# An expert's rows are learnt by 16 matmuls of 30 columns (place modulo 128, facts by row tile) instead of 80 of 6 columns

## The chip, the cores and the metric

The kernel runs on one core of one Trainium2 chip. The metric is the device time of a whole execution in microseconds (us), as the median of several runs. A time per stretch or per instruction comes from one profiled execution.

## The reference, cut to what matters

The program has three blocks on x of 2 x 1024 tokens of 256 numbers: a mixture-of-experts feed-forward (ffn "a"), attention, and the same feed-forward again (ffn "b"), each on normalised rows and added to x. The change is in the feed-forward, which runs twice. Each token takes its two best experts of 8. An expert has CAP = 640 places; the tokens that chose it get the places 0, 1, 2, ... in order, and what is past 640 is dropped.

```python
probs = softmax(xr @ Wg); gate_vals, expert_idx = top_k(probs, 2)
oh = one_hot(expert_idx.reshape(-1), E)
pos = sum((cumsum(oh, axis=0) - 1) * oh, axis=1)      # place in the expert
kept = pos < C
dispatch_mask = full((E, C), sentinel).at[flat_e, where(kept, pos, C)].set(slot, mode='drop')
dispatched = xr[dispatch_mask.reshape(-1) % S].reshape(E, C, d)
h = relu(einsum('ecd,edf->ecf', dispatched, w1))       # d = 256, f = 1024
expert_out = einsum('ecf,efd->ecd', h, w2)
out = einsum('ks,ksm->sm', combine_weights, rerouted)  # back to the tokens, weighted
```

## The kernel before, in words

`ffn` (called twice, tags a and b) first normalises the 16 token tiles of 128 tokens, turns them, and computes the gate (TensorE L335, L342). VectorE then finds the two best experts of each token, and two matmuls (L358, L359) count how many tokens before this one chose the same expert. From that VectorE makes `place` (L620, L621): for each token and each pair of expert and token tile the place within the expert, or -1 where the token did not choose it.

**Learning the rows of an expert.** The kernel must turn "token has place p" into "place p holds token i, with this weight". `make_takes` (VectorE, L631) compares, for each of 16 token tiles, a row of the numbers 0 to 639 with the tokens' places: `takes[:, t, :]` is a 128 x 640 matrix of ones and zeros (bf16). `facts` holds six bf16 numbers for each token, expert and tile: one, the token's index in two parts, its weight in three parts. TensorE multiplies: for each of 5 row tiles (128 places) and 16 token tiles one matmul with a 128 x 128 slice of `takes` as weights and 6 columns of `facts` as the moving side (L391), 80 matmuls for an expert, added up in the PSUM bank `learn`. ScalarE copies `learn` to `learnt` (L516), and VectorE's `find_rows` (L637 to L650) and `add_weights` (L654) make the row numbers and scales of it.

**Using them.** GpSimd's queue issues five indirect DMAs (`gather`, L303), one for each row tile, which fetch an expert's rows from the normalised tokens in HBM to `xe`. TensorE turns them (`turn_rows`, L406), ScalarE and VectorE split them into a high and a low part (L509, L694), TensorE does the product with w1 (`up_product`, L422: 8 parts f of 12 matmuls of 320 columns), ScalarE and VectorE do the relu and split (L526, L702), TensorE the product with w2 (`down_tile`, L442, five tiles of 24 matmuls), ScalarE copies (L535), and GpSimd adds to the result in HBM by five indirect DMAs (L314).

**Order.** Everything is written out by hand, in one loop over experts on each engine. On TensorE an expert's step is: `down_tile` of the expert before, tile 0; `turn_rows` 0; tile 1; `turn_rows` 1; tile 2; `turn_rows` 2; tiles 3 and 4; then `up_product`. Within it the next expert's learning is laid behind the parts f = 1, 2, 3:

```python
        LEARN_AFTER = {1: (0, 1), 2: (2, 3), 3: (4,)}
        LEARNT = 4
```

so 32, 32 and 16 of the 80 matmuls. After part f = 4 (LEARNT) ScalarE copies `learnt`, VectorE runs `make_current` (it waits until the adds of the expert before the last have landed) and `find_rows`, and GpSimd gathers. In the step that does the product of expert e with w1, VectorE makes the `takes` of expert e + 1 between the splits of the turned rows (`rest_rows` 0, 1, 2), 8 tiles ahead of split 1 and 8 ahead of split 2; `learn_ok` tells it that the old ones have been read.

**The start.** Expert 0 has nothing to hide behind. `learn_first` learns the three index facts with 80 matmuls of 3 columns as each of the 16 takes is made (L370), behind a matmul with zeros that opens the bank (L365). ScalarE copies (L546), `find_rows(0)` lets the gathers start, VectorE works out the weights (L669 to L684), and 80 more matmuls of 3 columns learn these (L379). Then VectorE makes the takes of expert 1, five tiles ahead of the first `rest_rows` (L694) and five ahead of the second; TensorE's second `turn_rows` waits for the first `rest_rows`.

Of the kernel before, what the change touches and what calls it, by code (L numbers as in the profile page):

```python
# [7 lines left out]
F32 = mybir.dt.float32  # L8
F32R = mybir.dt.float32r
BF16 = mybir.dt.bfloat16  # L10
# [6 lines left out]
P = 128  # L17
# [15 lines left out]
FACTS, ROWFACTS = 6, 3  # L33
LNG = 4
# [43 lines left out]
def ffn(nc, X, x_dram, Wg, w1, w2, xn_dram, acc, consts, out_dram, tag):  # L78
# [11 lines left out]
    with ExitStack() as ctx:  # L90
# [17 lines left out]
        slot_iota = sb("slot_iota", [P, CAP], F16)  # L108
        zeros = sb("zeros", [P, ROWTILES * FACTS], BF16)
# [27 lines left out]
        place = sb("place", [P, ET], F32)  # L137
        weighted = sb("weighted", [P, TOPK, TILES, EXPERTS], F32)
# [4 lines left out]
        takes = sb("takes", [P, TILES, CAP], BF16)  # L143
        learnt = sb("learnt", [P, ROWTILES, FACTS], F32)
# [45 lines left out]
        s_facts = sem("s_facts")  # L190
        s_first = sem("s_first")
        s_firstout = sem("s_firstout")
        takes_ok = sem("takes_ok")
        learn_ok = sem("learn_ok")
# [44 lines left out]
        LEARN_AFTER = {1: (0, 1), 2: (2, 3), 3: (4,)}  # L239
# [10 lines left out]
        def _(sp):  # L250
# [11 lines left out]
            for dst, src in ((before[:, :], consts["before"]), (onesb[:, :], consts["onesb"]),  # L262
                             (iota[:, :, :], consts["iota"]), (restart[:, :], consts["restart"]),
                             (slot_iota[:, :], consts["slot_iota"]), (spare[:, :], consts["spare"]),
                             (zeros[:, :], consts["zeros"])):
# [63 lines left out]
        def _(pe):  # L329
# [30 lines left out]

            def learn_first():

                pe.matmul(learn[:, 0:ROWTILES * FACTS], before[:, :], zeros[:, :], start=True, stop=False,  # L365
                          skip_group_check=True)
                for t in range(TILES):
                    pe.wait_ge(takes_ok, t + 1)
                    for r in range(ROWTILES):
                        mm = pe.matmul(learn[:, r * FACTS:r * FACTS + ROWFACTS], takes[:, t, r * P:(r + 1) * P],  # L370
                                       facts[:, 0, t, 0:ROWFACTS], start=False, stop=(t == TILES - 1),
                                       skip_group_check=True)
                mm.then_inc(s_first, 1)
                pe.wait_ge(s_facts, 1)

                pe.wait_ge(s_firstout, 1)
                for r in range(ROWTILES):
                    for t in range(TILES):
                        mm = pe.matmul(learn[:, r * FACTS + ROWFACTS:(r + 1) * FACTS],  # L379
                                       takes[:, t, r * P:(r + 1) * P], facts[:, 0, t, ROWFACTS:FACTS],  # L380
                                       start=(t == 0), stop=(t == TILES - 1))
                mm.then_inc(learn_ok, 1)

            def learn_rows(e, r):

                if r == 0:
                    pe.wait_ge(takes_ok, TILES * (e + 1))

                    wait(pe, learnt_ok, e)
# [1287 lines left out]
```

## Time and profile before

| | us |
|---|---|
| median of 3 runs | 1073.27 |
| the runs | 1070.84, 1073.27, 1075.65 |
| span of the profiled execution | 1069.0 |
| TensorE matmul busy in it | 923.4 |
| VectorE busy | 641.3 |
| ScalarE busy | 493.5 |
| GpSimd busy | 236.3 |

For the profiled execution there is the span, from its first to its last instruction; what lies around it is not recorded by itself. It is 4.3 us under the median of the runs and 1.8 us under the fastest of them. Engines in rows: PE is TensorE's matmuls, PEld its weight loads (they overlap matmuls), DVE VectorE, ACT ScalarE, POOL GpSimd; an L with a number is the line. Matmuls are pipelined: the duration of one (some 165 ns for a small one) says little, the distance from start to start says what it costs. ffn "a" goes from the start to about 319 us, attention to about 741 us, ffn "b" from there to the end.

### The profile page before, as it was taken

How to read it: one execution, taken by the hardware profiler on the slowest of the kernel's cores; microseconds unless marked ns; L12 is line 12 of the kernel's file. 1: busy time of each engine (PE TensorE's matmuls, PEld its weight loads, DVE VectorE, ACT ScalarE, POOL GpSimd, SP SyncE). 2: the span in 40 equal slices, each digit the busy share in tenths (PEclk: the TensorE clock that was granted, in tenths of full speed). 3: DMA queues.
4: the chain of work that ended last, by engine and by line, in shares of the span. 5: the costliest groups of instructions: out<-in, count | busy, mean ns of one | idle time of the engine just before them, and what ended most of it. 6: DMA issues, size and time to landing. Idle time of an engine off the chain costs nothing. (4 is left out here: it accounts for less than half of the span.)

```text
span 1069.0 us, 22853 instructions
## 1 busy us (share of the span) xinstructions
PE 923.4 (86%) x7726; PEld 724.2 (68%) x7726; DVE 641.3 (60%) x1736; ACT 493.5 (46%) x1123; POOL 236.3 (22%) x198
## 2 busy tenths in 40 slices
PE   6599999999983848979999999877879999999994
PEld 6489999999982632333444344326769999999994
DVE  6765566655424768757777777307765755567540
ACT  6144344543433430545656666663524454444540
POOL 0133343433420450000000000000014333443322
PEclk9999999999995875889999999998569999999997
DMA  9232454324417168950000000001804433544324
GB/s 330 98 92 49 116 128 117 86 62 118 89 21 208 38 148 110 124 115 2 0 1 1 0 0 1 1 1 26 299 26 124 118 79 68 123 123 118 78 26 104
DMA packets 60607, 90.04 MB, mean 84 GB/s; under 512 B 7793, under 2 KB 53105, under 8 KB 59953
## 3 DMA queue, kind: packets, MB, share of 16 engines
q1 hardware_dynamic: 45200, 68.43, 23.2%
q0 software_dynamic: 15360, 20.98, 11.6%
q8 instruction: 30, 0.49, 0.2%
q14 instruction: 17, 0.13, 0.0%
HBM read 67.90 MB, written 26.21 MB: 88 GB/s over the span
## 5 line engine op out<-in xcount | busy, mean ns | idle before, releaser
L1406 ACT ACTIVATE a_probs<-a_score 128x512 f32<-128x512 f32 (+3 forms) x384 | 174.1, 490 | 134.6 <-PE a_score L1312 102.1
L1421 DVE TENSOR_REDUCE a_piecemax<-a_mscore 128x1 f32<-128x512 f32 (+3 forms) x384 | 193.4, 551 | 64.1 <-PE a_mscore L1297 33.4
L1293 PE MATMUL a_mscore<-kt,qt 104*128 (+3 forms) x384 | 129.8, 357 | 19.6 <-SPq L1238 15.2
L1309 PE MATMUL a_score<-qt,kt 104*128 (+3 forms) x384 | 127.8, 339 | 16.8 <-ACT a_probs L1406 7.1
L702 DVE SCALAR_TENSOR_TENSOR hlo_a<-up_a,hhi_a 128x320 fp32r<-128x320 f32 x128 | 62.1, 490 | 85.5 <-ACT hhi_a L526 84.7
L702 DVE SCALAR_TENSOR_TENSOR hlo_b<-up_b,hhi_b 128x320 fp32r<-128x320 f32 x128 | 62.1, 490 | 85.3 <-ACT hhi_b L526 84.6
L1309 PEld LDWEIGHTS a_score<-qt,kt 104*128 (+1 forms) x384 | 37.1, 97 | 108.4 <-ACT a_probs L1406 54.6
L442 PE MATMUL down_a<-w2hi_a,hhi_a 128*128 128x256 f32 x320 | 92.2, 288 | 0.0
L442 PE MATMUL down_b<-w2hi_b,hhi_b 128*128 128x256 f32 x320 | 92.2, 288 | 0.0
L442 PE MATMUL down_b<-w2hi_b,hlo_b 128*128 128x256 f32 x320 | 90.5, 283 | 0.0
L442 PE MATMUL down_a<-w2hi_a,hlo_a 128*128 128x256 f32 x320 | 90.5, 283 | 0.0
L442 PE MATMUL down_a<-w2lo_a,hhi_a 128*128 128x256 f32 x320 | 90.5, 283 | 0.0
L442 PE MATMUL down_b<-w2lo_b,hhi_b 128*128 128x256 f32 x320 | 90.5, 283 | 0.0
L526 ACT ACTIVATE hhi_a<-up_a 128x320 fp32r<-128x320 f32 x128 | 56.0, 437 | 59.6 <-PE up_a L422 56.3
L526 ACT ACTIVATE hhi_b<-up_b 128x320 fp32r<-128x320 f32 x128 | 56.0, 437 | 59.5 <-PE up_b L422 55.7
L422 PE MATMUL up_a<-xthi_a,w1hi_a 128*128 128x320 f32 x256 | 82.2, 321 | 1.3 <-DVE xtlo_a L694 1.3
L422 PE MATMUL up_b<-xthi_b,w1hi_b 128*128 128x320 f32 x256 | 82.1, 321 | 1.3 <-DVE xtlo_b L694 1.3
L1329 PE MATMUL a_oT<-a_probs,a_vg 128*32 128x512 f32 (+3 forms) x768 | 82.7, 504 | 0.0
L303 POOL DMA_INDIRECT xe_b<-normalised,row_in_b x40 | 39.4, 985 | 188.3 <-DVE nrow_out_b L650 178.5
L314 POOL DMA_INDIRECT accumulated<-ysb_a,row_out_a x40 | 62.6, 1565 | 79.7 <-ACT ysb_a L535 74.8
L314 POOL DMA_INDIRECT accumulated<-ysb_b,row_out_b x40 | 62.7, 1568 | 79.0 <-ACT ysb_b L535 74.2
L422 PE MATMUL up_a<-xtlo_a,w1hi_a 128*128 128x320 f32 x256 | 80.2, 313 | 0.0
(266 smaller groups left out, 2216.0 us busy)
## 6 DMA issues: line engine op xcount, KB each, us to landing
w1raw_a<-in_L_ffn_w SPq DMA_DIRECT2D x8, 1024.0 KB, 6.5
w2raw_a<-in_L_ffn_w SPq DMA_DIRECT2D x8, 1024.0 KB, 5.7
w1raw_b<-in_L_ffn_w SPq DMA_DIRECT2D x8, 1024.0 KB, 6.8
w2raw_b<-in_L_ffn_w SPq DMA_DIRECT2D x8, 1024.0 KB, 5.6
q_parts<-p_parts SPq DMA_DIRECT2D x4, 768.0 KB, 3.9
qt<-q_parts SPq DMA_DIRECT2D x6, 512.0 KB, 19.9
qt<-q_parts SPq DMA_DIRECT2D x6, 384.0 KB, 14.9
X<-in_L_attn_x SPq DMA_DIRECT2D x4, 512.0 KB, 5.7
```

Of the source, the lines that this page charges most:

```text
L303: pool.indirect_dma_start(out=xe[:, r, :], out_offset=None, in_=xn_dram[:, :], in_offset=bass.IndirectOffsetOnAxis(ap=row_in[:, r:r + 1], ...
L314: pool.indirect_dma_start(out=acc[:, :], out_offset=bass.IndirectOffsetOnAxis(ap=row_out[:, r:r + 1], axis=0), in_=ysb[:, r, :], in_offset ...
L422: mm = pe.matmul(o, w[:, k, f * P:(f + 1) * P], x[:, a:a + HALFCAP], start=(n == 0), stop=(n == 3 * KD - 1))
L442: mm = pe.matmul(o, h[:, f, r * P:(r + 1) * P], w[:, f, :], start=(n == 0), stop=(n == 3 * KF - 1))
L526: act.activation(hhi[:, f, c * HALFCAP:(c + 1) * HALFCAP], up[i % 4][:, 0:HALFCAP], ACT.Relu).then_inc(hhi_ok, 1)
L702: dve.scalar_tensor_tensor(hlo[:, f, a:a + HALFCAP], up[i % 4][:, 0:HALFCAP], 0.0, hhi[:, f, a:a + HALFCAP].bitcast(F32), ALU.max, ALU.sub ...
L1293: mm = pe.matmul(mscore[m % NM][:, 0:w], qt[:, n * GROUP + hh, i * P:(i + 1) * P], kt[:, n, k0:k0 + w], start=True, stop=True)
L1309: mm = pe.matmul(score[s % NS][:, 0:w], kt[:, n, j * P:(j + 1) * P], qt[:, n * GROUP + hh, q0:q0 + w], start=True, stop=True)
L1329: mm = pe.matmul(oT[2 * HD * hh:2 * HD * (hh + 1), q0:q0 + w], vg[:, j, :], probs[t % 2][hh][:, 0:w], start=(j == 0), stop=(j == (BANK * ( ...
L1406: act.activation(probs[t % 2][hh][:, 0:w], score[s % NS][:, 0:w], ACT.Exp).then_inc(expd, 1)
L1421: dve.tensor_reduce(piecemax[:, hh, t:t + 1], mscore[m % NM][:, 0:MAX_PIECES[t][2]], AX.X, ALU.max, negate=True).then_inc(reduced, 1)
```

## The change

- `place` stays as it was before the last subtraction (1 to n, and 0 where the expert was not chosen). VectorE splits it into `whole` (the row tile, by rounding) and `within` (1 to 128 inside the tile). `intile` says for each token, expert and token tile in which of the 5 row tiles the place lies, as five ones or zeros.
- `takes` shrinks from 16 x 640 to 16 x 128: it compares `within` with 1 to 128.
- A new VectorE operation `tell` makes `told` = facts x intile, 16 tiles x 6 facts x 5 row tiles (480 numbers on each partition, bf16), once for each expert; for expert 0 in two halves (3 facts each).
- Learning is 16 matmuls with `takes[:, t, :]` as weights and the 30 columns of `told[:, t]`. For expert 0 it is 16 of 15 columns and 16 of 15. The opening matmul with zeros goes.
- The 16 matmuls of the next expert all lie behind part f = 3.
- `learnt` has its two inner axes exchanged.
- In the start VectorE has two operations for `whole`, one for `intile` of expert 0, one for `within`, and one `tell` ahead of the first takes (one subtraction goes), one `intile` for the experts 1 to 7 behind the takes of expert 0, one `tell` behind the weights, and a `tell` ahead of expert 1's takes. In the loop a `tell` stands ahead of the first 8 takes.
- Of the constants, slot_iota (160 KB) shrinks to 32 KB, and tile_iota takes the place of zeros.

```diff
...
-        slot_iota = sb("slot_iota", [P, CAP], F16)
-        zeros = sb("zeros", [P, ROWTILES * FACTS], BF16)
+        slot_iota = sb("slot_iota", [P, P], F16)
+        tile_iota = sb("tile_iota", [P, TILES, ROWTILES], F32)
...
-        takes = sb("takes", [P, TILES, CAP], BF16)
-        learnt = sb("learnt", [P, ROWTILES, FACTS], F32)
+        takes = sb("takes", [P, TILES, P], BF16)
+        told = sb("told", [P, TILES, FACTS, ROWTILES], BF16)
+        learnt = sb("learnt", [P, FACTS, ROWTILES], F32)
...
-        LEARN_AFTER = {1: (0, 1), 2: (2, 3), 3: (4,)}
+        LEARN_AFTER = 3
...
+            NR = ROWFACTS * ROWTILES
+            NF = FACTS * ROWTILES
+
             def learn_first():
-
-
-
-                pe.matmul(learn[:, 0:ROWTILES * FACTS], before[:, :], zeros[:, :], start=True, stop=False,
-                          skip_group_check=True)
+                pe.wait_ge(told_ok, 1)
                 for t in range(TILES):
                     pe.wait_ge(takes_ok, t + 1)
-                    for r in range(ROWTILES):
-                        mm = pe.matmul(learn[:, r * FACTS:r * FACTS + ROWFACTS], takes[:, t, r * P:(r + 1) * P],
-                                       facts[:, 0, t, 0:ROWFACTS], start=False, stop=(t == TILES - 1),
-                                       skip_group_check=True)
+                    mm = pe.matmul(learn[:, 0:NR], takes[:, t, :], told[:, t, 0:ROWFACTS, :].rearrange(
+                        "p f r -> p (f r)"), start=(t == 0), stop=(t == TILES - 1))
                 mm.then_inc(s_first, 1)
-                pe.wait_ge(s_facts, 1)
+                pe.wait_ge(told_ok, 2)
 
                 pe.wait_ge(s_firstout, 1)
-                for r in range(ROWTILES):
-                    for t in range(TILES):
-                        mm = pe.matmul(learn[:, r * FACTS + ROWFACTS:(r + 1) * FACTS],
-                                       takes[:, t, r * P:(r + 1) * P], facts[:, 0, t, ROWFACTS:FACTS],
-                                       start=(t == 0), stop=(t == TILES - 1))
+                for t in range(TILES):
+                    mm = pe.matmul(learn[:, NR:NF], takes[:, t, :], told[:, t, ROWFACTS:FACTS, :].rearrange(
+                        "p f r -> p (f r)"), start=(t == 0), stop=(t == TILES - 1))
                 mm.then_inc(learn_ok, 1)
 
-            def learn_rows(e, r):
-
-                if r == 0:
-                    pe.wait_ge(takes_ok, TILES * (e + 1))
-
-                    wait(pe, learnt_ok, e)
+            def learn_rows(e):
+
+                pe.wait_ge(takes_ok, TILES * (e + 1))
+                pe.wait_ge(told_ok, e + 2)
+
+                wait(pe, learnt_ok, e)
                 for t in range(TILES):
-                    mm = pe.matmul(learn[:, r * FACTS:(r + 1) * FACTS], takes[:, t, r * P:(r + 1) * P],
-                                   facts[:, e, t, :], start=(t == 0), stop=(t == TILES - 1))
-                if r == ROWTILES - 1:
-                    mm.then_inc(learn_ok, 1)
+                    mm = pe.matmul(learn[:, 0:NF], takes[:, t, :], told[:, t, :, :].rearrange("p f r -> p (f r)"),
+                                   start=(t == 0), stop=(t == TILES - 1))
+                mm.then_inc(learn_ok, 1)
...
-                    if more:
-                        for r in LEARN_AFTER.get(f, ()):
-                            learn_rows(e + 1, r)
+                    if more and f == LEARN_AFTER:
+                        learn_rows(e + 1)
...
-            step(dve.tensor_scalar(place[:, :], place[:, :], -1.0, None, ALU.add))
+
+            step(dve.tensor_scalar(whole[:, :], place[:, :], -(P + 1) / 2, 1.0 / P, ALU.add, ALU.mult))
+            step(dve.tensor_scalar(whole[:, :], whole[:, :], ROUND, -ROUND, ALU.add, ALU.add))
+            dve.tensor_tensor(intile[:, 0, :, :], whole[:, 0:TILES].rearrange("p (t o) -> p t o", o=1).to_broadcast(
+                [P, TILES, ROWTILES]), tile_iota[:, :, :], ALU.is_equal).then_inc(s_split, 1)
+            dve.scalar_tensor_tensor(within[:, :], whole[:, :], -float(P), place[:, :], ALU.mult,
+                                     ALU.add).then_inc(s_split, 1)
+            dve.wait_ge(s_split, 2)
+
+            def tell(e, a, b):
+
+                own = slice(e, e + 1) if isinstance(e, int) else bass.ds(e, 1)
+                n = b - a
+                dve.tensor_tensor(
+                    told[:, :, a:b, :],
+                    facts[:, own, :, a:b].rearrange("p o t (f u) -> p (o t) f u", u=1).to_broadcast(
+                        [P, TILES, n, ROWTILES]),
+                    intile[:, own, :, :].rearrange("p o t (u r) -> p (o t) u r", u=1).to_broadcast(
+                        [P, TILES, n, ROWTILES]), ALU.mult).then_inc(told_ok, 1)
 
             def make_takes(e, ts):
 
@@ -626,16 +643,18 @@
                     if t == 0:
 
                         wait(dve, learn_ok, e)
-                    at = place[:, t + e * TILES:t + e * TILES + 1] if isinstance(e, int) else \
-                        place[:, bass.ds(e * TILES + t, 1)]
+                        if not isinstance(e, int) or e:
+                            tell(e, 0, FACTS)
+                    at = within[:, t + e * TILES:t + e * TILES + 1] if isinstance(e, int) else \
+                        within[:, bass.ds(e * TILES + t, 1)]
...
+            tell(0, 0, ROWFACTS)
             make_takes(0, range(TILES))
+            dve.tensor_tensor(
+                intile[:, 1:, :, :],
+                whole[:, TILES:].rearrange("p (e t o) -> p e t o", e=EXPERTS - 1, o=1).to_broadcast(
+                    [P, EXPERTS - 1, TILES, ROWTILES]),
+                tile_iota[:, :, :].rearrange("p (o t) r -> p o t r", o=1).to_broadcast(
+                    [P, EXPERTS - 1, TILES, ROWTILES]), ALU.is_equal).then_inc(s_split, 1)
...
-            dve.sem_inc(s_facts, 1)
+            tell(0, ROWFACTS, FACTS)
+            dve.wait_ge(s_split, 3)
...
```

## Rows read from the trace of the kernel before

**Rows 1.** The page: busy time of TensorE, and the granted clock in 40 slices.

```profile
PE 923.4 (86%) x7726; PEld 724.2 (68%) x7726; DVE 641.3 (60%) x1736; ACT 493.5 (46%) x1123; POOL 236.3 (22%) x198
...
PEclk9999999999995875889999999998569999999997
```

**Rows 2.** Stages: stretch, length, busy of PE, PEld, DVE, ACT, POOL, PEclk, DMA, GB/s.

```profile
855.00:888.00 33.00, 31.59 (x304) 31.08 (x304) 20.20 (x54) 15.02 (x35) 12.29 (x11) 1.00 0.44 102
```

**Rows 3.** The chain that ended last, in ffn b: start, length, what.

```profile
788.68 6.09 PE up_b L422 x24
...
858.70 3.52 PE up_b L422 x24
862.22 0.80 PE learn_b L391 x32
...
867.56 0.40 PE learn_b L391 x16
```

**Rows 4.** Waits from 849 to 882.7: us in total, times, longest.

```profile
PE turn_b L406 <- DMA xe_b<-normalised,row_in_b: 2.5, 2, 1.4
```

**Rows 5.** Instructions on the tile learn_b, 820 to 850: ns min/median/max, first and last start.

```profile
L391 PE MATMUL learn_b<-facts_b,takes_b x80: 164/165/178, 828.9 to 834.6; 128*128 x80
```

**Rows 6.** Timeline of TensorE round a first block of learning in ffn a: start, length.

```profile
57.04 0.31 PE L422 MATMUL up_a<-xthi_a,w1lo_a 128*128 128x320 f32 x1
...
57.19 0.96 PE L391 MATMUL learn_a<-facts_a,takes_a 128*128 128x6 bf16 x32
...
58.01 0.39 PE L422 MATMUL up_a<-xthi_a,w1hi_a 128*128 128x320 f32 x1
```

**Rows 7.** Groups of VectorE instructions by line: busy us, mean ns, idle before.

```profile
L631 DVE TENSOR_SCALAR takes_b<-slot_iota_b,place_b 128x640 bf16<-128x640 f16 x128 | 40.5, 389 | 0.0
...
L684 DVE TENSOR_TENSOR facts_b<-wrest_b,facts_b 128x128 bf16<-128x128 f32 x1 | 0.6, 585 | 0.0
```

**Rows 8.** Timeline of VectorE in find_rows, two small operations in a row.

```profile
838.10 0.16 DVE L637 TENSOR_TENSOR nidx_b<-learnt_b 128x5 f32<-128x5 f32 x1
838.18 0.16 DVE L638 TENSOR_SCALAR nidx_b<-learnt_b 128x5 f32<-128x5 f32 x1
```

**Rows 9.** Timeline of all engines in the start of ffn b.

```profile
769.79 0.27 PE L358 MATMUL down_b<-countb_b,before_b 128*128 128x128 bf16 x1 [4.10 <-DVE priorb_b L614]
...
769.85 0.32 PE L359 MATMUL down_b<-priorb_b,onesb_b 128*128 128x128 bf16 x1
...
770.52 0.23 DVE L621 TENSOR_SCALAR place_b<-place_b 128x128 f32<-128x128 f32 x1
770.79 4.82 DVE L631 TENSOR_SCALAR takes_b<-slot_iota_b,place_b 128x640 bf16<-128x640 f16 x16
...
776.00 0.17 ACT L546 COPY learnt_b<-learn_b 128x15 f32<-128x15 f32 x1 [5.61 <-PE learn_b L370]
...
780.60 2.29 PE L379 MATMUL learn_b<-facts_b,takes_b 128*128 128x3 bf16 x80 [4.64 <-DVEq L685]
...
782.75 1.09 PE L406 MATMUL up_b<-identf_b,xe_b 128*128 128x128 f32 x4
...
783.42 1.70 DVE L631 TENSOR_SCALAR takes_b<-slot_iota_b,place_b 128x640 bf16<-128x640 f16 x5
...
785.86 1.08 PE L406 MATMUL turn_b<-identf_b,xe_b 128*128 128x128 f32 x4 [2.02 <-DVE xtlo_b L694]
```

**Rows 10.** Issue to landing: gathers (776 to 788), then adds (820 to 829; ns, first and last start).

```profile
DMA to landing us min/median/max: 3.2/3.4/3.5
...
L314 POOL DMA_INDIRECT accumulated<-ysb_b,row_out_b x3: 1548/1549/1554, 820.9 to 826.8; - x3
...
DMA to landing us min/median/max: 3.7/3.8/4.2
```

**Rows 11.** TensorE by stretches, ffn b: length, busy (count), PEclk, DMA, GB/s.

```profile
792.00:793.00 1.00, 1.00 (x5) 0.50 0.00 0
...
794.00:795.00 1.00, 1.00 (x22) 1.00 0.00 0
```

More of the change, by code:

```diff
@@ L33 @@
 FACTS, ROWFACTS = 6, 3
+ROUND = 1.5 * 2.0 ** 23
 LNG = 4
@@ L137, in ffn @@
         place = sb("place", [P, ET], F32)
+        whole = sb("whole", [P, ET], F32)
+        within = sb("within", [P, ET], F32)
+        intile = sb("intile", [P, EXPERTS, TILES, ROWTILES], BF16)
         weighted = sb("weighted", [P, TOPK, TILES, EXPERTS], F32)
@@ L189, in ffn @@
         s_pos = sem("s_pos")
-        s_facts = sem("s_facts")
         s_first = sem("s_first")
@@ L193, in ffn @@
         takes_ok = sem("takes_ok")
+        told_ok = sem("told_ok")
+        s_split = sem("s_split")
         learn_ok = sem("learn_ok")
@@ L264, in _ @@
                              (slot_iota[:, :], consts["slot_iota"]), (spare[:, :], consts["spare"]),
-                             (zeros[:, :], consts["zeros"])):
+                             (tile_iota[:, :, :], consts["tile_iota"])):
                 sp.dma_start(dst, src).then_inc(s_const, 16)
@@ L515, in copy_learnt @@
                 a = ROWFACTS if isinstance(e, int) and e == 0 else 0
-                act.copy(learnt[:, :, a:], learn[:, 0:ROWTILES * FACTS].rearrange(
-                    "p (r f) -> p r f", f=FACTS)[:, :, a:]).then_inc(learnt_ok, 1)
+                act.copy(learnt[:, a:, :], learn[:, a * ROWTILES:FACTS * ROWTILES].rearrange(
+                    "p (f r) -> p f r", r=ROWTILES)).then_inc(learnt_ok, 1)
             def relu(e, f):
@@ L545, in _ @@
             act.wait_ge(s_first, 1)
-            act.copy(learnt[:, :, 0:ROWFACTS], learn[:, 0:ROWTILES * FACTS].rearrange(
-                "p (r f) -> p r f", f=FACTS)[:, :, 0:ROWFACTS]).then_inc(s_firstout, 1)
+            act.copy(learnt[:, 0:ROWFACTS, :], learn[:, 0:ROWFACTS * ROWTILES].rearrange(
+                "p (f r) -> p f r", r=ROWTILES)).then_inc(s_firstout, 1)
             copy_learnt(0)
@@ L634, in find_rows @@
             def find_rows(e):
-                dve.tensor_tensor(nidx[:, 0, :], learnt[:, :, 1], learnt[:, :, 2], ALU.add).then_inc(s_idx, 1)
-                dve.tensor_scalar(nidx[:, 2, :], learnt[:, :, 0], -1.0, 1.0, ALU.mult, ALU.add).then_inc(s_idx, 1)
+                dve.tensor_tensor(nidx[:, 0, :], learnt[:, 1, :], learnt[:, 2, :], ALU.add).then_inc(s_idx, 1)
+                dve.tensor_scalar(nidx[:, 2, :], learnt[:, 0, :], -1.0, 1.0, ALU.mult, ALU.add).then_inc(s_idx, 1)
                 done = 2 if isinstance(e, int) and e == 0 else 5 * e + 3
@@ L652, in add_weights @@
             def add_weights(e):
-                dve.tensor_tensor(nscale[:, :], nidx[:, 1, :], learnt[:, :, 5], ALU.add).then_inc(s_idx, 1)
+                dve.tensor_tensor(nscale[:, :], nidx[:, 1, :], learnt[:, 5, :], ALU.add).then_inc(s_idx, 1)
             def pair_weights():
-                dve.tensor_tensor(nidx[:, 1, :], learnt[:, :, 3], learnt[:, :, 4], ALU.add).then_inc(s_idx, 1)
+                dve.tensor_tensor(nidx[:, 1, :], learnt[:, 3, :], learnt[:, 4, :], ALU.add).then_inc(s_idx, 1)
             def read_learnt(e):
@@ L1587, in constants @@
     }
-    c["slot_iota"] = np.broadcast_to(np.arange(CAP, dtype=np.float16), (P, CAP)).copy()
-    c["zeros"] = np.zeros((P, ROWTILES * FACTS), bf)
+    c["slot_iota"] = np.broadcast_to(np.arange(1, P + 1, dtype=np.float16), (P, P)).copy()
+    c["tile_iota"] = np.broadcast_to(np.arange(ROWTILES, dtype=np.float32), (P, TILES, ROWTILES)).copy()
     c["spare"] = (TOKENS + np.arange(ROWTILES)[None, :] * P + r[:, None]).astype(np.float32)
```

## The prediction

> **What bounds the kernel now.** First the page: TensorE's matmuls are busy 86% of the span, and the clock granted to TensorE is full in nearly all slices of the two feed-forwards [rows 1]. An average doesn't say what one stage is worth, so next the stages: in a stretch of 33 us in the loop over experts, about one expert long, PE is busy 31.59 us, VectorE 20.20, ScalarE 15.02 and GpSimd 12.29, at full clock [rows 2]. TensorE sets the pace there. The chain that ended last says the same: through each expert it runs along PE, and the learning lies on it, as two pieces of 0.80 and one of 0.40 us between parts of the product with w1 [rows 3]. The waits show the one thing besides TensorE: PE waits for gathered rows, 2.5 us in two waits around one expert's end, the longest 1.4 [rows 4]. These gathers start after part f = 4 of the product, so they too hang on TensorE's progress. Whatever shortens PE's work ahead of that point moves the gathers as well.
>
> **Term 1: the learning in the loop.** Each expert has 80 matmuls of 6 columns [rows 5]. Their durations of 165 ns overlap and are not their price. The price is in the timeline: the last matmul of the product ahead of a block starts at 57.04, the first behind it at 58.01 [rows 6]. Without learning the distance would be that of two such matmuls, 3.52 us / 24 = 0.147 us [rows 3]. So 32 matmuls cost 0.97 - 0.147 = 0.82 us, 25.7 ns each, and 80 cost 2.06 us. The chain's 2 x 0.80 + 0.40 agrees, and blocks of 32 and 16 cost in proportion, so putting all of them in one block gains nothing by itself.
>
> The change leaves 16 of 30 columns. No learning matmul of 30 columns in a row of others is in the trace. From below the bound is 25.7 ns each: more columns won't be cheaper. From above: two 128-column bf16 matmuls with their own weights end at 769.79 + 0.27 = 770.06 and 769.85 + 0.32 = 770.17, 0.11 us apart [rows 9] at half clock [rows 11], so 0.055 us at full clock. I take 25.7 ns, because columns are not what costs now: 320 columns pass in 147 ns [rows 3], 0.46 ns each, so six columns are 3 of the 25.7 ns, and thirty would be 14, still inside. 16 x 25.7 ns = 0.41 us, a gain of 1.65 us for an expert. Seven experts of each feed-forward are learnt this way: 14 x 1.65 = 23.1 us. With 55 ns it would be 14 x (2.06 - 0.88) = 16.5 us; with 24 columns laid wholly on top (25.7 + 11 = 37 ns) 20.5 us. The Trainium skill (TensorE: Matmul & The Clock Gate, section Back-to-back issue gap) has a rule that speaks against the change: a sustained stream of weight load and matmul takes about 81 ns for each matmul at 128 columns. By that price 16 cost 1.30 us, and the term would be 14 x 0.76 = 10.6 us. Rows 6 show 25.7 ns at six columns, and no row here shows 30.
>
> Does it stay a gain? PE's wait for gathered rows should stay as it is, 1 to 2.5 us for an expert, not grow: from the end of the learning to the first `turn_rows` PE does parts 4 to 7 and down tile 0, which the change leaves alone, and the gathers are released inside that stretch by `find_rows`. `make_current`, just ahead of it on VectorE, waits for the last adds: issued from 826.8 and landed up to 4.2 us later [rows 10], so by 831.0, while VectorE's find_rows began at 838.1 [rows 8]. 1.65 us less leave over 5 us there. On PE, nothing queues up behind the new waits (`told_ok`): `told` is made ahead of `takes`, which PE waits for anyway.
>
> **Term 2: VectorE in the loop, nothing.** 16 comparisons of 640 numbers take 4.82 us, 0.30 each [rows 9]; with 128 numbers the bounds are 0.08 us, the distance of two tiny operations [rows 8], and 0.30. A line by size between these gives 0.12; keeping the whole size-independent part of the long one (0.30 - 512 x 0.26 ns = 0.17) gives the other inner value. I take 0.14. `tell` is new: 480 products. VectorE's shape in the trace nearest to it is 128 numbers in strided bf16, 585 ns [rows 7], 160 of which a tiny operation has too [rows 8]: up to 3.3 ns for a number, so 1.7 us; at 1 ns for a number 0.65 us. I take 0.65, since `told` is written densely. So an expert costs VectorE 2.2 + 0.65 us instead of 4.8, and PE, not VectorE, is the bound [rows 2]. Even at 1.7 us it is less than before. ScalarE's copy is of the same 30 numbers.
>
> **Term 3: the start of each feed-forward.** Here VectorE is on the path [rows 9].
> - Ahead of the first takes: one subtraction goes (0.27 us start to start); two for `whole` (0.54), one `intile` of 80 numbers and one `within` (together 0.45) and a half `tell` (240 numbers, 0.35; up to 0.95) come. +1.07 us, up to +1.7.
> - The takes: 16 x 0.14 = 2.3 instead of 4.8 us, -2.5 (bounds -3.5 and 0). PE keeps up, and one matmul instead of five is left behind the last: -0.15.
> - `intile` for the other experts, 560 numbers, 0.7 us (up to 1.9 by rows 7), fills VectorE's wait for the copy, about 0.5 us: +0.2, up to +1.4.
> - So `find_rows(0)` and the gathers come 1.4 us earlier.
> - The second half of learning takes 0.45 instead of 2.29 us, less 0.4 for its `tell`. Before, it ended just as the first turn could begin, at 782.75; now the rows are what is late. A gather lands 3.2 to 3.5 us after its issue [rows 10], and TensorE's turn comes at about 781.1 (-1.6). The takes of expert 1 ahead of the first split were 1.70 us; with `tell` they are 1.3 and start earlier; so the second turn, at 785.86 before, now waits for the fourth gather, to about 783.7, and the third for the fifth, to about 785.0. Everything behind it keeps its distance: the first product starts 1.5 us earlier.
>
> That is 1.5 us each, 3.0 us for both; at the bounds 0 and 2.6 each. The clock could take some of it: 24 matmuls at the first product's start took 6.09 us [rows 3] against 3.52 later, and the clock rose to full between 793 and 794 [rows 11]. I assume that it rises as long behind the product's start as before. Constants and the missing matmul with zeros are hidden behind earlier loads, or 0.1 us: nothing.
>
> **Sum.** 23.1 + 0 + 3.0 = 26 us. Against the profiled execution's span of 1069.0 that is 1043; against the median of the runs, 4.3 us above the span, 1047.3. I carry the gain over to the median.
>
> **The rivals.**
> - *Thirty columns are not nearly as cheap as six.* For it: the weights-and-columns pair of rows 9 at 0.055 us. Against it: six columns fill only a tenth of their spacing. 16.5 + 3 = 19.5 us, so 1054. By the skill's 81 ns named above it would be 10.6 + 3 = 13.6, so 1060. Chance 0.13 for the two.
> - *PE's gain comes back as waiting for rows.* It needs the gathers to be held by something else than PE's progress, the landed adds or the hand-over on VectorE. Then the wait of rows 4 grows by up to 1.65 us for each expert, and only term 3 is left: 1070. Rows 8 and 10 leave over 5 us, so chance 0.03.
> - *The change makes it slower: the clock.* The place is TensorE behind the learning block and at the turns, where PE waits. If the clock fell to half during the loop, a matmul of the product would cost 0.254 instead of 0.147 us [rows 3], some 0.42 us lost for each us spent so. It decides from about 62 us of low clock on (26 / 0.42) in the two loops; with 90 us of it the result is 1085. Against it: the loop ran at 1.00 with the same waits, and what is taken out is narrow work. Chance 0.02.
> - *The change does less than it says,* because learning matmuls were not on the path after all: against that stand rows 3 and the distance in rows 6. I give it nothing of its own.
>
> **How the numbers follow.** The forecast has 0.82; the rivals 0.13, 0.03 and 0.02. About 0.5% (5.4 us) is what a measurement of this kernel can tell from no change. Forecast and first rival are faster by more than that, 0.95; the second rival is the same, 0.03; the third slower, 0.02. The forecast's own range: startup gains between 0 and 2.6 us each and a spacing between 25.7 and 37 ns give 20.5 to 28.3 us, so 1045 to 1053; the runs before lay 2.4 us to either side of the median, which widens it to 1043 to 1055. The first rival's nearer end, 1054, is inside.
>
> **What would show it.** In the changed kernel's profile: one block of 16 matmuls for an expert behind f = 3, with about 0.56 us between the starts around it (0.41 + 0.147); an expert's period shorter by 1.65 us; PE's waits at `turn_rows` as before; `takes` at some 0.24 us duration and `tell` near 0.65; ScalarE's first copy of `learnt`, at 776.00 before, 1.6 us earlier against `place`, and the first product 1.5 us earlier. Wrong would be: a spacing over 40 ns, a wait at the turns grown by over 0.5 us, a slice of the loops with a lower clock, or VectorE ahead of PE in the chain within the loop.

## The result, and the profile after

The changed kernel takes 1039.56 us (median of 4 runs, 1037.96 to 1041.32), the kernel before beside it 1072.05 us (4 runs, 1069.2 to 1075.65). The ratio is 0.9703, 95% interval 0.9676 to 0.973: faster by 3%. The forecast was 1047.3 us within 1043 to 1055, so the direction was right and the time fell below the range. The gain is 32.5 us and not 26.

The profiled execution spans 1038.5 us, against 1069.0 before, 30.5 less. These are the page's busy times, the granted clock and the queue of instruction fetches (packets, MB, share of the engines' time); before, the last line read 30 packets:

```profile
PE 887.8 (85%) x6572; PEld 692.7 (67%) x6572; DVE 618.8 (60%) x1762; ACT 494.0 (48%) x1123; POOL 238.1 (23%) x198
...
PEclk9999999999986966889999999999559999999998
...
q8 instruction: 25, 0.41, 0.2%
```

Against [rows 1], TensorE is 35.6 us less busy, with 1154 matmuls fewer; VectorE is only 22.5 less busy. The chain shows where: start, length, what, for the product of one expert in the loop.

```profile
836.88 7.04 PE up_b L422 x48
843.92 0.41 PE learn_b L392 x16
844.33 1.87 PE up_b L422 x12
```

One block of 16 takes 0.41 us, 25.6 ns each. The second number to see is 1.87: twelve matmuls of the product. Undisturbed they cost 3.52 / 2 = 1.76 us [rows 3], and the 48 ahead of the block cost 7.04 / 4 = 1.76 for each twelve. The twelve behind a learning block cost 0.11 us more. Most of it lies between the first and the second matmul of the product behind the block, which start 0.23 us apart (0.147 elsewhere):

```profile
844.18 0.40 PE L422 MATMUL up_b<-xthi_b,w1hi_b 128*128 128x320 f32 x1
844.41 0.30 PE L422 MATMUL up_b<-xtlo_b,w1hi_b 128*128 128x320 f32 x1
```

The kernel before has three such places in an expert, seen in its own chain of the same stretch:

```profile
863.02 1.87 PE up_b L422 x12
...
865.69 1.87 PE up_b L422 x12
...
867.96 1.87 PE up_b L422 x12
```

VectorE's two groups by line (busy us, mean ns, idle before), `takes` and the new `tell`:

```profile
L650 DVE TENSOR_SCALAR takes_b<-slot_iota_b,within_b 128x128 bf16<-128x128 f16 x128 | 22.6, 252 | 0.0
...
L633 DVE TENSOR_TENSOR told_b<-facts_b,intile_b 128x480 bf16 x6 | 3.9, 652 | 0.0
```

The start of ffn b in the timeline (start, length, engine, what, in brackets the idle time ahead and its releaser), to be held against [rows 9]:

```profile
754.17 0.27 PE L364 MATMUL down_b<-countb_b,before_b 128*128 128x128 bf16 x1 [4.10 <-DVE priorb_b L613]
...
755.91 0.41 DVE L633 TENSOR_TENSOR told_b<-facts_b,intile_b 128x240 bf16<-128x240 bf16 x1
...
756.23 2.69 DVE L650 TENSOR_SCALAR takes_b<-slot_iota_b,within_b 128x128 bf16<-128x128 f16 x16
...
759.21 0.17 ACT L545 COPY learnt_b<-learn_b 128x15 f32<-128x15 f32 x1 [4.44 <-PE learn_b L374]
...
764.27 0.60 PE L381 MATMUL learn_b<-told_b,takes_b 128*128 128x15 bf16 x16 [5.10 <-DVE told_b L633]
...
767.87 1.09 PE L406 MATMUL turn_b<-identf_b,xe_b 128*128 128x128 f32 x4 [1.49 <-DVE xtlo_b L721]
...
771.34 0.64 PE L422 MATMUL up_b<-xthi_b,w1hi_b 128*128 128x320 f32 x1 [0.92 <-DVE xtlo_b L721]
```

From the counting matmul to the copy of `learnt` it is 759.21 - 754.17 = 5.04 us, and was 776.00 - 769.79 = 6.21: 1.17 earlier. To the first product it is 771.34 - 754.17 = 17.17, and was 788.68 - 769.79 = 18.89: 1.72 earlier. In ffn a the same distance went from 18.88 to 17.42.

What I had not forecast stands in the first step of each loop over experts, between the product of expert 0 and that of expert 1. It is 36.97 us in ffn a and 36.69 in ffn b before, 32.83 and 33.95 after, so 4.1 and 2.7 us less, while the mean of the twelve later steps goes from 33.41 to 31.71, 1.7 less. These are the gathers of that step in ffn a, from issue to landing, and TensorE's wait for them ahead of its second turn (total, times, longest), first before:

```profile
PE turn_a L406 <- DMA xe_a<-normalised,row_in_a: 2.4, 1, 2.4
...
DMA to landing us min/median/max: 2.8/5.8/6.7
```

and after:

```profile
PE turn_a L406 <- DMA xe_a<-normalised,row_in_a: 1.1, 1, 1.1
...
DMA to landing us min/median/max: 2.7/3.7/5.5
```

**Where the 30.5 us are**, each from the starts in the two traces:

| | us |
|---|---|
| product and learning of an expert, to its first gather: 14.31 to 12.51, times 14 | -25.2 |
| the two starts: 1.46 and 1.72 | -3.2 |
| wait ahead of the second turn in the first step: a 2.36 to 1.10, b 2.23 to 1.39 | -2.1 |
| low clock behind the first product: a 5.4 to 3.1 us of it, b 5.1 to 4.9 (2.6 x 0.45) | -1.2 |
| waits at the turns in the twelve later steps: 16.2 to 17.5 together | +1.3 |

That is 30.4. Two of the rows were in the forecast, three were not. In ffn b the low clock is the stretch at 0.50, 1.2 GHz. In ffn a the clock's records begin only at the rise, and the time ahead of it is read from the product's matmuls: they start 0.267 us apart, as they do at 0.50 in ffn b. Against 0.147 at full clock that is 0.45 us lost for each us at the low one.

### The profile page after: what moved, and what is told of

It reads as the page before. It is cut to its first block and busy times, and to the rows that moved or that the text cites. A ratio compares the mean times of both kernels' runs of the same rounds, so it can differ in the third digit from the quotient of the medians.

```text
span 1038.5 us, 20405 instructions
## 1 busy us (share of the span) xinstructions
PE 887.8 (85%) x6572; PEld 692.7 (67%) x6572; DVE 618.8 (60%) x1762; ACT 494.0 (48%) x1123; POOL 238.1 (23%) x198
## 5 line engine op out<-in xcount | busy, mean ns | idle before, releaser
L422 PE MATMUL up_b<-xtlo_b,w1hi_b 128*128 128x320 f32 x256 | 80.0, 313 | 0.0
L422 PE MATMUL up_b<-xthi_b,w1lo_b 128*128 128x320 f32 x256 | 80.0, 313 | 0.0
L422 PE MATMUL up_a<-xthi_a,w1lo_a 128*128 128x320 f32 x256 | 79.6, 311 | 0.0
```

The costliest lines, as they stand in the source:

```text
L422: mm = pe.matmul(o, w[:, k, f * P:(f + 1) * P], x[:, a:a + HALFCAP], start=(n == 0), stop=(n == 3 * KD - 1))
```

## The experiments

The theories at this point: A, the surplus in the loop is the block borders (0.11 us at each, three places become one); B, the shorter first step is not what the changed instructions do but something that the change shifts in time; rival to B, it is the start, whose earlier or fewer operations leave the first gathers alone. A rival to the forecast's price of a matmul was still to be tested as well: that columns cost.

**Both kernels once more**, unchanged, with more runs and a second profile.

> The kernel before, unchanged, to see what a second profiled execution shows. Theory A (the change itself shortens the first expert's step by more than its learning, by an earlier rise of the clock and a shorter wait for gathered rows): the second profile repeats the first, 36.97 us from the first product to the second in ffn a and 36.69 in ffn b, low clock for 5.5 and 5.2 us behind the first product's start, PE waits 2.4 and 2.2 us for the rows. Theory B (these two are chance of one execution): the numbers move by about 1 us between executions of the same kernel. Time: ratio 1.00 within 0.003.

> The changed kernel, unchanged. Theory A: 32.83 us (a) and 33.95 us (b) from the first product to the second, low clock for 3.1 and 5.0 us, waits of 1.1 and 1.4 us, as in its first profile. Theory B: at least one of them returns by 1 us or more towards the kernel before. Time: ratio 0.970 within 0.004 against the kernel before on the same chip.

Before: 1070.42 us, ratio 0.9987 [0.9973, 1.0001]; after: 1039.63 us, 0.9712 [0.969, 0.9734]. In this batch the kernel before has a median of 1071.6 us over 19 runs. The 1073.27 of the first three runs was 1.7 us high, and a forecast that starts from it is 1.7 us high too. The second profile of after repeats the first step: 33.46 and 33.29 us, waits of 1.48 and 1.22. That of before has 35.84 and 37.57. Its step in ffn a is 1.1 us shorter than in the first profile and that in ffn b 0.9 longer, so the step varies in one and the same kernel.

**The change for experts 1 to 7 only.** Expert 0 is learnt the old way, with takes of 640 numbers; the split of `place` moves behind it.

```diff
+                for t in range(TILES):
+                    pe.wait_ge(takes_ok, t + 1)
+                    for r in range(ROWTILES):
+                        mm = pe.matmul(learn[:, r * FACTS:r * FACTS + ROWFACTS], takes_wide[:, t, r * P:(r + 1) * P],
+                                       facts[:, 0, t, 0:ROWFACTS], start=False, stop=(t == TILES - 1),
...
+                    if isinstance(e, int) and e == 0:
+                        dve.tensor_scalar(takes_wide[:, t, :], slot_wide[:, :], placem[:, t:t + 1], None,
+                                          ALU.is_equal).then_inc(takes_ok, 1)
+                        continue
```

> The change for experts 1 to 7 only; expert 0 is learnt as before, with 640-wide takes and 160 matmuls, and the split of the places is made while TensorE learns the weights of expert 0. My sum: 14 x 1.65 = 23.1 us less than before, nothing at the start: about 1049 us at a median of 1072 before, ratio 0.978. Theory A for the surplus adds up to 3.6 us if it hangs on the loop (lighter VectorE in the first expert's step): 0.975. If the surplus hangs on the start: 0.978. Rival (thirty columns cost 55 ns): ratio 0.985.

1042.4 us, 0.9733 [0.9715, 0.9751], 2.8 us above after. That is lower than my sum (0.978) and near the ratio with the whole surplus in the loop (0.975). The first step is as short as in after (32.89 and 33.88). So the surplus doesn't come from the start.

**The change for expert 0 only.** The experts 1 to 7 are learnt by 80 matmuls of 6 columns in three blocks.

```diff
+        LEARN_AFTER = {1: (0, 1), 2: (2, 3), 3: (4,)}
...
+                    mm = pe.matmul(learn[:, r * FACTS:(r + 1) * FACTS], takes_wide[:, t, r * P:(r + 1) * P],
+                                   facts[:, e, t, :], start=(t == 0), stop=(t == TILES - 1))
```

> The change for expert 0 only; experts 1 to 7 are learnt as before, with 640-wide takes and 80 matmuls each. My sum: 3.0 us less (1.5 in each feed-forward), ratio 0.997. If the whole surplus of the first expert's step comes from the new start (clock and waits), 3.0 + 3.6 = 6.6 us less, ratio 0.994. With e3 it should add up to the whole change, about 31 us.

1070.45 us, 0.9986 [0.9968, 1.0004]. The start itself is shorter as it is in after, 17.29 and 17.16 us to the first product. But behind it the first steps take 37.76 and 38.63 us, with waits of 2.79 and 2.64 us; in ffn a the low clock lasts 6.2 us. What the start gives is within the variation of the step behind it, and a median over ten runs does not show it. From this run alone one would have said that the start is worth nothing; from loop-only against after (2.8 us) it is worth what was forecast. The traces carry the 3.2 us; the times by themselves leave 1 to 3.

**What varies in the first step.** The profile's page has a queue with packets of 16 KB, the instruction fetches. This table says where each stands in 17 of the 18 first steps of nine profiles, all with the old order of the parts. The remaining one, ffn a of before-again, has its fetch just ahead of the fourth gather, and there 1.40 us of waiting in two pieces. "Again" stands for the second profile of an unchanged kernel. "Inside" is between the issue of the fourth gather and the second turn, which waits for it.

| fetch | steps | wait ahead of the second turn, us |
|---|---|---|
| inside | before a, b; before-again b; start only a, b; and four in the kernels with extra matmuls below | 2.23 to 3.00 |
| outside | after a, b; after-again a, b; loop only a, b; and two in the kernels with extra matmuls | 1.10 to 1.48 |

There is no overlap. The kernel with tripled takes, further below, has the same order, and its two steps fit: outside, 1.35 and 1.44.

The gather itself says the same. From its issue the fourth one takes 6.6 to 7.4 us to land in the nine steps with the fetch inside, and 5.4 to 6.0 in the other eleven. The load of the next w2, a megabyte, is issued 0.25 us ahead of the fourth gather in all twenty, so its place is not what differs. The packets show where the time goes. The fourth and the fifth gather move 64 packets of 4 KB between them. With the fetch outside, the last one starts at most 0.4 us behind the fifth last. With it inside, the last four trail, and the last one starts 0.8 to 1.7 us behind the fifth last. Four of 64 is the share of one of the 16 DMA engines, and the fetch is one packet of 1.0 to 1.2 us. So it looks as if that packet held up one engine, whose part of the gather then came last; the records don't name a packet's engine, so this is worked out and not seen.

In before the fetch is at 76.1, the window 71.83 to 78.77. This is the traffic in it by queue (packets, MB, share of the engines' time): the weights, the gathers, the fetch.

```profile
q1 hardware_dynamic: 1065, 1.15, 59.9%
q0 software_dynamic: 284, 0.52, 33.3%
q8 instruction: 1, 0.02, 0.9%
```

And after, 67.4 to 73.1, with a fetch only at 77.8:

```profile
q1 hardware_dynamic: 1040, 1.05, 58.5%
q0 software_dynamic: 231, 0.48, 37.1%
```

The DMA engines are nearly full in both (94 and 96% of their time), with the megabyte of the next w2. The loop has 64 matmuls fewer for an expert in TensorE's code, each with its weight load, and the kernel has 25 fetches instead of 30, which fall at other times. So theory B gets a concrete form: not fewer instructions as such, but where their fetch falls. It says that instructions without any work for the result can bring the long wait back.

**64 matmuls once, behind the learning of expert 1.** They read `takes` and a constant and write into an unused half of the bank `learn`.

```diff
+                for n in range(4 if isinstance(e, int) and e == 1 else 0):
+                    for t in range(TILES):
+                        pe.matmul(learn[:, BANK // 2:BANK // 2 + 30], takes[:, t, :], before[:, 0:30],
+                                  start=(t == 0), stop=(t == TILES - 1))
```

> The changed kernel with 64 more matmuls of 30 columns (into unused columns of the bank) once in each feed-forward, behind the learning of expert 1; the loop over experts is as in the changed kernel. Theory A (the surplus of the first loop step comes from where the 16 KB instruction fetch falls: before the change it fell while the gathers and the w2 load were under way, afterwards 4 us behind them): the fetch moves back into the gathers of the first step, and PE's wait ahead of the second turn grows from 1.1 to 1.5 us there to over 2; the step costs 1.65 us more for the matmuls and about 1 us for the wait, so 5.3 us for both feed-forwards against the changed kernel. Rival (the wait depends on VectorE's load): the wait stays at 1.1 to 1.5, and 3.3 us in all.

1046.48 us, 0.9779 [0.9753, 0.9804]: 6.9 us by the medians for 2 x 1.6 us of work. In the profile (an execution of 1043.08 us) the first step of ffn a takes 37.88 us, with the fetch at 73.2 inside 69.45 to 76.71, and that of ffn b 34.88 us with its fetches at 786.3 and 804.0, outside 793.40 to 799.40. The wait in ffn a:

```profile
PE turn_a L410 <- DMA xe_a<-normalised,row_in_a: 2.7, 1, 2.7
```

in ffn b it is 1.42. So the changed loop gets the old wait by padding, in ffn a. Behind that wait stand 3.4 us at half clock, which cost 1.5 us more. That makes 3.2 us of matmuls, some 1.3 of wait and 1.5 of clock; the medians differ by more, over runs from 1043.08 to 1050.75. But the padding also lengthens TensorE's own step. The next one does not.

**The same 64 matmuls at the start**, behind the first learning of expert 0, where TensorE waits for VectorE anyway.

```diff
                 mm.then_inc(s_first, 1)
+                for n in range(4):
+                    for t in range(TILES):
+                        pe.matmul(up[0][:, 0:30], takes[:, t, :], before[:, 0:30],
+                                  start=(t == 0), stop=(t == TILES - 1))
                 pe.wait_ge(told_ok, 2)
```

> The changed kernel with the 64 more matmuls of 30 columns put where PE has nothing to do, behind the first learning of expert 0, into a bank that is free then. They cost no time on the path, but TensorE's instructions behind them lie 128 instructions further on, as in the kernel with the padding behind expert 1's learning. If the place of the 16 KB instruction fetch makes the long wait in the first loop step: in ffn a the fetch lies between the fourth gather's issue and the second turn, and PE waits over 2 us there; in ffn b, where the padding did not put it there before, 1.1 to 1.5 us. If it was the added time: 1.1 to 1.5 us in both.

One run: 1040.2 us, the kernel before beside it 1069.11. The padding takes no time from the path: the first product of ffn a starts at 49.52 (49.58 in after). In ffn a the fetch is at 71.6, inside 67.39 to 74.41. The wait, and the traffic of 67.3 to 74.5:

```profile
PE turn_a L410 <- DMA xe_a<-normalised,row_in_a: 2.4, 1, 2.4
```

```profile
q1 hardware_dynamic: 1054, 1.11, 59.6%
q0 software_dynamic: 285, 0.52, 34.1%
q8 instruction: 1, 0.02, 0.9%
```

In ffn b, same kernel, the fetches are at 783.3 and 801.0, outside 790.15 to 796.13. Its wait is short:

```profile
PE turn_b L410 <- DMA xe_b<-normalised,row_in_b: 1.4, 1, 1.4
```

Both placements in one kernel, and each has its wait, 1.0 us apart. The fourth gather lands 6.8 and 5.7 us after its issue. In the total the effect can't be told from none by one run.

**The price of columns: 64 more matmuls of 128 columns** in every learning block.

```diff
+                for n in range(4):
+                    for t in range(TILES):
+                        pe.matmul(learn[:, BANK // 2:BANK // 2 + 128], takes[:, t, :], before[:, 0:128],
+                                  start=(t == 0), stop=(t == TILES - 1))
```

> The changed kernel with 64 more matmuls of 128 columns, each with its own 128 x 128 weights, behind each learning block of experts 1 to 7 (into unused columns of the bank). If the columns set the price from some width on: 128 x 0.46 = 59 ns each, 3.8 us an expert, 53 us in all over the changed kernel. If the price that I took as an upper bound in the prediction (0.055) holds: 49 us. By the skill's 81 ns: 73 us. If the price is the 25.7 ns of six columns whatever the width: 23 us.

1095.58 us, 1.024 [1.0215, 1.0264], 56 us above after. The chain has the price:

```profile
843.81 0.41 PE learn_b L392 x16
844.21 3.58 PE learn_b L397 x64
847.80 1.83 PE up_b L426 x12
```

3.58 / 64 = 56 ns with 128 columns, 25.6 with 30. From start to start within a block it is 25.0 ns with 6 and with 30 columns, and 55.8 with 128. So columns do cost from somewhere between 30 and 128 on, and the change stays under that point. The upper bound that I took from a pair of matmuls [rows 9], 55 ns, was right for 128 columns. Fourteen blocks cost 14 x 3.58 = 50 us; the remaining 3 to 6 us of the time are again in the first steps, where the fetches are inside in both feed-forwards (waits of 3.00 and 2.42). The profile carries 53 us (1091.4 against 1038.5).

**VectorE as the cover.** Each `takes` in the loop is made three times, two of them into a spare buffer.

```diff
+                    if not isinstance(e, int) or e:
+                        for n in range(2):
+                            dve.tensor_scalar(spill[:, n, t, :], slot_iota[:, :], at, None, ALU.is_equal)
```

> The changed kernel, with each of the 16 comparisons of experts 1 to 7 made three times by VectorE (twice into spare room). VectorE's load in the loop is then above that of the kernel before (16 x 2 x 0.14 = 4.5 us more for an expert, 7.3 in all against 4.8 before). My term 2 (VectorE is off the path): same time as the changed kernel within 2 us. Rival (lighter VectorE is part of the surplus): 4 us or more slower.

1049.71 us, 0.981 [0.9793, 0.9827], 10 us above after, more than I had expected. A step takes 32.19 us instead of 31.7, because TensorE's third turn waits for VectorE's split (one expert, total, times, longest):

```profile
PE turn_b L407 <- DVE xtlo_b L725: 0.4, 1, 0.4
```

It is up to 0.67 us in an expert. The profiled execution shows 6.8 of the 10 us (1045.3 against 1038.5), 6.0 of them in the steps. In the first step the second turn still waits only 1.35 and 1.44 us, although VectorE has more to do than in the kernel before: the short wait does not come from a lighter VectorE. So VectorE is hidden at the load of the change, where no such wait exists, but not at any load: with some 5 us more for an expert it sets part of the pace, although its busy share is far below TensorE's.

**The waits that remain: learning one part earlier.** The gathers are released behind f = 4. If they hang on TensorE's progress, they can start sooner.

```diff
-        LEARN_AFTER = 3
-        LEARNT = 4
+        LEARN_AFTER = 2
+        LEARNT = 3
```

> The changed kernel with the learning behind part 2 instead of 3 and the copy of learnt, find_rows and so the gathers behind part 3 instead of 4. PE's matmuls are the same; the gathers start 1.76 us earlier against PE. If the wait at the second turn (1.1 to 2.1 us, mean 1.4 in each of 14 steps) is nothing but late gathers, it shrinks to about 0: 14 x 1.4 = 19 us less than the changed kernel. If the load of w2 (which saturates the DMA engines, and starts at a fixed distance from PE's last part) also had held the gathers, nearly the same, as they now land ahead of it. Rival (make_current's wait for the adds of the expert before comes to bind, VectorE stalls, and the relu behind it): less than half of that.

1019.07 us, 0.9508 [0.949, 0.9526]: 20 us faster than the changed kernel, and the best version together with the next. A step takes 30.05 us and TensorE has no wait at the turns in it. Stages of about one expert (stretch, length, busy of PE, PEld, DVE, ACT, POOL, PEclk, DMA, GB/s), this kernel:

```profile
838.00:868.00 30.00, 30.00 (x243) 29.90 (x243) 18.36 (x56) 14.93 (x36) 12.75 (x11) 1.00 0.49 113
```

and the changed kernel:

```profile
837.00:869.00 32.00, 30.48 (x246) 30.18 (x245) 18.54 (x55) 15.27 (x36) 12.79 (x10) 1.00 0.45 107
```

PE goes from 30.48 of 32 us busy to 30.00 of 30.

**Two parts earlier** (1 and 2 in the same two lines).

> The changed kernel with learning behind part 1 and the gathers behind part 2, 3.5 us earlier than in the changed kernel. PE's wait is gone already in the version with part 3, so 19 us less as there. Rival: the adds of the expert before (last one issued 1.45 us after the product's start, landed 4.2 us later) land only 5.6 us after the product's start, and VectorE would reach make_current at about 5.5 us: near the edge, so 0 to 14 us lost against the version with part 3.

1018.6 us, 0.9504 [0.949, 0.9518], step 30.05 us: the same. With no wait left there is nothing more to take.

**The kernel before, one part earlier.** Is that gain one that the change opened, or one of its own?

```diff
-        LEARN_AFTER = {1: (0, 1), 2: (2, 3), 3: (4,)}
-        LEARNT = 4
+        LEARN_AFTER = {0: (0, 1), 1: (2, 3), 2: (4,)}
+        LEARNT = 3
```

> The kernel before with its learning behind parts 0, 1, 2 instead of 1, 2, 3 and the copy and gathers behind part 3 instead of 4. The waits for rows (1.4 us in each of 12 steps, 2.5 in the first ones) go there as well: 12 x 1.4 + 2 x 2.5 = 22 us less than before, ratio 0.980, so that the learning's gain (27 us without the waits) and the earlier gathers (20 us) are worth the same with or without each other.

1050.54 us, 0.9797 [0.9766, 0.9828], step 31.94 us, no waits at the turns either. 0.9797 x 0.9712 = 0.9515, and 0.9508 is measured: within the intervals each gain is the same with and without the other. The later steps, as means over both profiles of before (33.42) and of after (31.64), nearly agree: 33.42 - 31.94 = 1.48 us without the change, 31.64 - 30.05 = 1.59 with it. The change itself is worth 31.94 - 30.05 = 1.89 us where nothing waits, and 33.42 - 31.64 = 1.78 where gathers are waited for. In this kernel the clock rose to full only 12.8 and 12.3 us behind the first product, with learning blocks already in part 0. Its first steps are as long as in before (36.98 and 36.83 us), although nothing waits in them: the clock took back there what the waits gave. The fetch now falls inside the fifth gather, which lands 7.1 and 6.7 us after its issue; in the changed kernel with this order it falls outside, and the fifth gather takes 5.8 and 5.9 us.

## Why the prediction was wrong below its range, point by point

- **Term 1, the price of a learning matmul: right.** "I take 25.7 ns, because columns are not what costs now": 16 take 0.41 us, 25.6 each. The rival that columns cost is true at 128 columns (56 ns) and not at 30. The Trainium skill's 81 ns for a sustained pair of weight load and matmul at 128 columns (TensorE: Matmul & The Clock Gate, section Back-to-back issue gap) is not what this kernel shows: 64 such pairs went at 56. The same section of the Trainium skill has an issue floor of about 25 ns for 1 to 64 columns. The traces agree with it, at 25.7 for 6 columns and 25.6 for 30.
- **"putting all of them in one block gains nothing by itself": wrong.** I had taken 0.147 us off [rows 6] for the product's own distance and put the rest on the 32 learning matmuls. The first start behind a block was read, the twelve matmuls behind it were not: they take 1.87 us, not 1.76, as the second starts 0.23 us behind the first. The changed loop has one such place for an expert instead of three. By the chains, learning goes from 2 x 0.80 + 0.40 = 2.00 to 0.41 us, 1.59 less, and two borders less are 2 x 0.11 = 0.22: 1.81, where the starts measure 1.80. The term had 1.65, 14 x 0.15 = 2.1 us short. The two edits of the term, fewer matmuls and one block, were not separated by a run; the 1.87 stands in both traces.
- **"PE's wait for gathered rows should stay as it is": right for the later steps, wrong for the first.** Twelve later steps wait 1.3 us more in all, 0.1 each. The first step waits 2.1 us less in all. I had looked at what the change removes from the engines and at the DMAs that the kernel issues; the fetch of the instructions themselves is one too, and 64 matmuls fewer in the code move it.
- **Term 2, VectorE: right as used.** `tell` takes 652 ns (0.65 forecast), 412 in its half; a `takes` of 128 costs 2.69 / 16 = 0.17 us from start to start, where I took 0.14. My two inner values were 0.12 and 0.17, and the upper was the true one. "Hidden" holds at this load only, as the tripled takes show.
- **Term 3, the start: right in size, 3.2 for 3.0.** The copy of `learnt` came 1.17 us earlier and not 1.4 or 1.6: the takes took 0.4 us more than forecast. The first product came 1.46 and 1.72 earlier, for 1.5.
- **"I assume that it rises as long behind the product's start as before": not so, by luck.** Low clock lasted 2.6 us less in this profile, worth 1.2 us. In repeats it goes both ways: 4.6 and 3.3 us in the second profile of before, 3.6 and 3.8 in that of after. The price that I gave a us of it, 0.42, was low as well. The 0.254 us for a matmul is 6.09 us over 24 matmuls [rows 3], and the clock rose to full 5.1 us into these 6.09; at the low clock it is 0.267, so 0.45.
- **"I carry the gain over to the median": cost 3.2 us.** Before's median of three was 4.3 us above its span, after's median is 1.1 above its. 1.7 us of that are the three runs, which lay higher than 19 later ones. The rest is that one profiled execution needn't be at the median: that of after is the slowest of its four runs (1041.32).

The miss is 1047.3 - 1039.6 = 7.7 us. The sum to compare, in us: block borders 2.1, the first step's waits 2.1, the clock 1.2, the start 0.2, less 1.3 for the later waits, make 4.3; 3.2 for the reference. That is 7.5, and 0.2 are not placed. The range failed on its lower side for a reason of form: it varied the terms that I had, each between its bounds, and its best case was 28.3 us. No term stood for waits and clock becoming better, though the same text listed what they would do if they became worse.

**What stays open.** Shown is that the wait goes with the place of the fetch in every first step, that padding moves both, and that four of 64 packets trail when the fetch is inside. That these four belong to the engine with the fetch is worked out. The two padded kernels have one profile each. No run keeps the 80 small matmuls and puts them in one block, so the 0.11 us of a border is read from traces and not tested by itself. Why the clock's rise varies is open too.

**The other rivals.** The gain did not come back as waiting for rows: 0.1 us of 1.8 did for an expert. The clock did not fall in the loop of the changed kernel, but the place named for it, the turns where TensorE waits, is the one where it does fall now and then in other profiles (below), for 3.4 us and not for 62.

## What to carry to other kernels

Small matmuls with their own weights are paid by the instruction here, not by the column, up to at least 30 columns: make fewer and wider ones, and count each block of them laid into a dense stream (0.1 us beside its own matmuls here). Look at what a chain of gathers hangs on before shortening what stands around it: two constants were worth another 20 us, with or without this change. When code on an unrolled or looped path gets shorter or longer, its instruction fetches move; a us or two per loop can come or go by that, so give the range that much on both sides.

## What the runs showed of the hardware that I had not expected

A fetch of instructions shares the DMA engines with the data. Where it falls among gathers while the weights' megabyte keeps the engines full (59.9% and 33.3% of their time, with 0.9% for the fetch), the fourth gather lands after 6.6 to 7.4 us and not after 5.4 to 6.0, and TensorE waits 2.2 to 3.0 us for it and not 1.1 to 1.5. Four of the nine long waits were followed by 3.4 us at half clock; none of the short ones was. Stretches of TensorE in the second profile of before, ffn b (length, busy, PEclk, DMA, GB/s), the first right behind a wait of 2.40 us:

```profile
813.50:816.90 3.40, 3.40 (x18) 0.50 0.89 267
817.00:820.00 3.00, 3.00 (x27) 1.00 0.07 15
```

At 0.50, the 1.2 GHz level, this costs 3.4 x 0.45 = 1.5 us. It was after waits of 2.40, 2.42, 2.64 and 2.67 us, and not after 2.23, 2.36, 2.43, 2.79 and 3.00, so the length of the wait alone does not decide it.
